# A graph network with two edge layers: vectors stored by component in all tables, fewer product columns, norm stream moved

### What is the reference?

```
h = relu(layernorm(x));  x = x + L0(h)      # first edge layer, residual on h inside
h = relu(layernorm(x));  x = x + L1(h)      # second edge layer, then feed-forward

L0, L1, per edge:
  s, v   = equivariant_layernorm(node)                    # 64 scalars, 32 x 3 vectors
  ms, mv = s[src] @ Ws_src + s[dst] @ Ws_dst,  the same for v, per component d
  w      = radial weights of the edge (224)               # L0: one product, L1: a small MLP
  ds, dv = tensor product of (ms, mv) with the edge direction y, weighted by w
  logits, values = linear maps of ds, dv                  # L0: gates and a second tensor product
  a      = softmax of the logits over the edges of one dst
  out    = segment_sum(a * values) @ projection
L1, per node (feed-forward):
  s2, v2 = equivariant_layernorm(x + out)
  fs, fv = (s2 @ f1_ws + f1_bs) * a0,  (v2 @ f1_wv) * a0
  x + out + (silu(fs[:128]) @ f2_ws + f2_bs,  (fv * sigmoid(fs[128:])) @ f2_wv) * a0
```

### What does the change do?

1. Columns of a node row go from vector-major (c, d) to component-major (d, c): x is reordered on the host before the launch and the result put back after it. With this order the three row blocks of the input weights reach only columns 0 to 127, 0 to 159, and 0 to 63 with 96 to 159; the third feed-forward block reaches 96 columns, the last 64. The products take those columns alone.
2. The steps of the first edge layer are unrolled (the second's were already).
3. In the second edge layer the remaining norm pieces are done ahead of the first tile of a step, the row factors of the next group begin after seven gaps of this step, the row sums of the group after it follow in the same stream, and one relu of ScalarE changes places with a scaling.

```diff
 # edges
-        LOOPED = range(DEPTH - 1, STEPS if layer == 0 else STEPS - 1)
         def run_steps(run, body):
             first = lambda g: kinds_at(g)[0] if kinds_at(g) else None
-            if layer == 1:
-                for g in range(STEPS + DEPTH - 1):
-                    body(groups(g, 0), units_before(g), kinds_at(g), g < STEPS - 1, first(g + 1))
-                return
-            for g in range(LOOPED.start):
-                body(groups(g, 0), units_before(g), kinds_at(g), True, first(g + 1))
-            with run.Fori(0, len(LOOPED)) as i:
-                body(groups(i, LOOPED.start), i * U + units_before(LOOPED.start), KINDS, True, KINDS[0])
-            for g in range(LOOPED.stop, STEPS + DEPTH - 1):
-                body(groups(g, 0), units_before(g), kinds_at(g), False, first(g + 1))
+            for g in range(STEPS + DEPTH - 1):
+                body(groups(g, 0), units_before(g), kinds_at(g), g < STEPS - 1, first(g + 1))
 # TensorE, kind A
-                        nc.tensor.matmul(o[:, 0:D], T0, l["in0"], start=True, stop=False)
-                        nc.tensor.matmul(o[:, 0:D], T1, l["in1"], start=False, stop=False)
-                        nc.tensor.matmul(o[:, 0:D], T2, l["in2"], start=False, stop=True)
+                        ends = o[:, 0:2 * 96].rearrange("p (n c) -> p n c", n=2)[:, :, 0:C0]
+                        nc.tensor.matmul(o[:, 0:D], T1, l["in1"], start=True, stop=True)
+                        nc.tensor.matmul(o[:, 0:P], T0, l["in0"], start=False, stop=True, skip_group_check=True)
+                        nc.tensor.matmul(ends, T2, l["in2"].rearrange("p (n c) -> p n c", n=2), start=False, stop=True, skip_group_check=True)
 # ScalarE, layer 1
+                            if norm and (kind, j) in RELU_AT[kinds] and kinds == "BA":
+                                relu(at["N"], RELU_AT[kinds][kind, j])
                             for n in VECTORS_AT[kinds].get((kind, j), ()):
                                 vectors(at["A"], n)
-                            if norm and (kind, j) in RELU_AT[kinds]:
+                            if norm and (kind, j) in RELU_AT[kinds] and kinds == "A":
                                 relu(at["N"], RELU_AT[kinds][kind, j])
 # VectorE, layer 1
-                    pieces = row_stats(t, 1)
+                    pieces, QUIET = row_stats(t, 1), 7
                     def body(at, base, kinds, norm, ahead):
                         nonlocal pieces
+                        gaps = 0
+                        def more():
+                            nonlocal gaps
+                            gaps += 1
+                            if gaps > QUIET:
+                                next(pieces, None)
+                        straight(pieces)
+                        if norm:
+                            pieces = row_factors(t, at["N"])
+                            if at["N"] + 1 < STEPS:
+                                pieces = chain(pieces, row_stats(t, at["N"] + 1))
                         for j in range(EG):
-                            if norm and j == 1:
+                            if kinds == "A" and j == EG - 1:
                                 straight(pieces)
-                                pieces = row_factors(t, at["N"])
-                            if norm and j == EG - 1 and at["N"] + 1 < STEPS:
-                                if kinds == "A":
-                                    straight(pieces)
-                                rest = row_stats(t, at["N"] + 1)
-                                for k in range(K // 2):
-                                    next(rest)
-                                pieces = chain(pieces, rest)
-                            tile(t, at, j, kinds, lambda: next(pieces, None))
+                            tile(t, at, j, kinds, more)
 # feed, TensorE
-                        nc.tensor.matmul(out, f0[:, slot, at], c["ov0"], start=True, stop=True)
+                        nc.tensor.matmul(out[:, 0:96], f0[:, slot, at], c["ov0"], start=True, stop=True)
                         nc.tensor.matmul(out[:, 0:C0], hid[:, slot, at], c["o"], start=False, stop=True, skip_group_check=True)
-                        nc.tensor.matmul(out[:, C0:D], f12[:, slot, at], c["ov12"], start=False, stop=True,
-                                         skip_group_check=True).then_inc(o_mm, 1)
+                        nc.tensor.matmul(out[:, 96:D], f12[:, slot, at], c["ov12"], start=True, stop=True).then_inc(o_mm, 1)
 # feed, ScalarE
-                                                    y[:, (at - 1) % YB, j, C0:D].rearrange("p (c d) -> p d c", d=3), ACT.Copy,
+                                                    y[:, (at - 1) % YB, j, C0:D].rearrange("p (d c) -> p d c", d=3), ACT.Copy,
```

More of the change, by code:

```diff
@@ L47 @@
 M0, M1 = 128, 64
-W0 = dict(in0=(P, D), in1=(P, D), in2=(P, D), beta0=(P, 1), beta1=(P, 1), beta2=(64, 1), gam0=(P, 1),
+W0 = dict(in0=(P, P), in1=(P, D), in2=(P, P), beta0=(P, 1), beta1=(P, 1), beta2=(64, 1), gam0=(P, 1),
           gam1=(P, 1), gam2=(64, 1), rad=(P, WN), first=(P, 160), second=(P, P), third=(P, P), svT=(C0, P), wg=(C0, C1),
           out0=(P, 96), out1=(P, 160), out2=(P, 96), out0r=(P, 1), out1r=(P, 1), out2r=(P, 1), root0=(P, 1), root1=(P, 1), root2=(64, 1), p0=(P, D), p1=(P, D), dot=(P, C0))
-W1 = dict(in0=(P, D), in1=(P, D), in2=(P, D), beta0=(P, 1), beta1=(P, 1), beta2=(64, 1), gam0=(P, 1),
-          gam1=(P, 1), gam2=(64, 1), mbias=(1, D), r1=(P, 64), r2=(P, 64), rad=(P, WN), rg1=(64, 1),
+W1 = dict(in0=(P, P), in1=(P, D), in2=(P, P), beta0=(P, 1), beta1=(P, 1), beta2=(64, 1), gam0=(P, 1),
+          gam1=(P, 1), gam2=(64, 1), mbias=(1, C0), r1=(P, 64), r2=(P, 64), rad=(P, WN), rg1=(64, 1),
           rbe1=(64, 1), rg2=(64, 1), rbe2=(64, 1), first=(P, P), second=(P, P), third=(P, P),
           p0=(P, D), p1=(P, D), dot=(P, C0), fill=(P, D))
-W2 = dict(s=(P, 2 * P), gs=(P, 1), b0=(65, 65), v=(P, P), gv=(P, 1), o=(M0, C0), ov12=(P, CV), ov0=(P, D))
+W2 = dict(s=(P, 2 * P), gs=(P, 1), b0=(65, 65), v=(P, P), gv=(P, 1), o=(M0, C0), ov12=(P, C0), ov0=(P, 96))
 W_ALL = dict(ident=(P, P), low=(P, P), cen0=(P, P), cen1=(P, P))
@@ L307, in _ @@
                 sp.wait_ge(vec, 2)
-                sp.dma_start(a["in2"][64:65], w["mrow0"]).then_inc(rows_in, 16)
-                sp.dma_start(b["in2"][64:65], w["mrow1"]).then_inc(rows_in, 16)
+                sp.dma_start(a["in2"][64:65, 0:C0], w["mrow0"]).then_inc(rows_in, 16)
+                sp.dma_start(b["in2"][64:65, 0:C0], w["mrow1"]).then_inc(rows_in, 16)
                 sp.wait_ge(rows_in, 32)
@@ L317, in _ @@
                     for k in range(3):
-                        last = nc.tensor.matmul(ps[0:1, n, 0:D], l[f"beta{k}"], l[f"in{k}"][0:64] if k == 2 else l[f"in{k}"], start=(k == 0), stop=(k == 2))
+                        rows = slice(0, 64 if k == 2 else P)
+                        last = nc.tensor.matmul(ps[0:1, n, 0:C0], l[f"beta{k}"], l[f"in{k}"][rows, 0:C0], start=(k == 0), stop=(k == 2))
                 last.then_inc(pe_done, 1)
@@ L325, in _ @@
                     for k in range(2):
-                        last = nc.tensor.matmul(ps[:, 3 + n, k * D:(k + 1) * D], w["all"][f"cen{k}"], l[f"in{k}"], start=True, stop=True)
+                        last = nc.tensor.matmul(ps[:, 3 + n, k * D:k * D + l[f"in{k}"].shape[1]], w["all"][f"cen{k}"], l[f"in{k}"], start=True, stop=True)
                 last.then_inc(pe_done, 1)
@@ L337, in _ @@
                 dve.wait_ge(pe_done, 1)
-                t.mark(v.tensor_copy(w["mrow0"], ps[0:1, 0, 0:D]))
-                t.mark(v.tensor_tensor(w["mrow1"], ps[0:1, 1, 0:D], b["mbias"], ALU.add))
+                t.mark(v.tensor_copy(w["mrow0"], ps[0:1, 0, 0:C0]))
+                t.mark(v.tensor_tensor(w["mrow1"], ps[0:1, 1, 0:C0], b["mbias"], ALU.add))
                 for k in range(3):
@@ L370, in _ @@
                     for k in range(2):
-                        t.mark(v.tensor_copy(l[f"in{k}"], ps[:, 3 + n, k * D:(k + 1) * D]))
+                        t.mark(v.tensor_copy(l[f"in{k}"], ps[:, 3 + n, k * D:k * D + l[f"in{k}"].shape[1]]))
                 v.tensor_scalar(c["s"], c["s"], c["gs"], None, ALU.mult).then_inc(ff_scaled, 1)
@@ L1300, in first_edges @@
                 def first_edges(at, base, kinds, norm, ahead):
[L1301 to L1305, removed]
+                    g = at["A"]
+                    t = Tick(dve, vec, 0, 0, ticks_before(g))
                     for j in range(EG):
@@ L1997, in build @@
         w["ident"], w["low"] = w["all"]["ident"], w["all"]["low"]
-        w["mrow0"], w["mrow1"] = sb("message_bias0", [1, D])[:], sb("message_bias1", [1, D])[:]
+        w["mrow0"], w["mrow1"] = sb("message_bias0", [1, C0])[:], sb("message_bias1", [1, C0])[:]
         flags = {n: sb(n, [P, T + EG], I32) for n in ("src", "dst", "row")}
@@ L2059, in value_rows @@
     for d in range(3):
-        out[:, SW + d * VW:SW + (d + 1) * VW, C0 + d::3] = pv.reshape(H, VW, C1)
```

(17 more changed lines are left out.)

### What did one profiled run look like?

How to read it: one execution, slowest core, us unless ns; L and a number is a source line. 1 busy time by engine, 2 the same in 40 slices (tenths; PEclk the granted TensorE clock), 3 DMA queues, 4 the chain that set the end, 5 groups by cost and what they waited for, 6 DMA issues and landing times. The chain is left out here.

```text
span 3368.4 us, 77921 instructions
## 1 busy us (share of the span) xinstructions
PE 2468.4 (73%) x16926; PEld 2167.2 (64%) x16926; DVE 2986.7 (89%) x15269; ACT 2202.5 (65%) x6676; POOL 1534.0 (46%) x1308
## 2 busy tenths in 40 slices
PE   1000699999999588874777777776476479999998
PEld 0000599999998577754666666665366457777776
DVE  7999799999999888867999999998888678888885
ACT  3888577777777344444666666665244378888885
POOL 1444555555553488874455544452377501111111
PEclk9999999999999799997999999998688889999999
DMA  4887433332331255541111111110255466666663
GB/s 175 323 320 299 140 94 94 94 95 86 95 94 60 38 70 68 69 59 50 48 51 51 51 49 48 50 51 26 100 165 162 123 182 148 160 146 160 146 144 52
DMA packets 156526, 373.64 MB, mean 111 GB/s; under 512 B 42298, under 2 KB 85338, under 8 KB 145552
## 3 DMA queue, kind: packets, MB, share of 16 engines
q1 hardware_dynamic: 66640, 249.49, 21.5%
q0 software_dynamic: 89664, 121.73, 19.6%
HBM read 210.91 MB, written 167.15 MB: 112 GB/s over the span
## 5 line engine op out<-in xcount | busy, mean ns | idle before, releaser
L939 PE MATMUL e_tp<-weights_all,e_normed 128*128 128x128 f32 x1176 | 202.6, 283 | 566.8 <-DMA e_normed<-table_g,dst 345.1
L939 PEld LDWEIGHTS e_tp<-weights_all,e_normed 128*128 128x128 f32 x1176 | 145.2, 150 | 607.6 <-issue 537.4
L992 ACT COPY e_turned<-e_tp 128x384 f32<-128x384 f32 x980 | 468.4, 478 | 75.9 <-PE e_tp L939 54.8
L1532 POOL DMA_INDIRECT out<-a_rows,row x196 | 310.5, 1584 | 131.9 <-ACT a_rows L1608 106.6
L1781 POOL DMA_DIRECT2D out<-f_o x98 | 83.5, 852 | 598.8 <-DVE f_o L1836 590.1
L912 POOL DMA_INDIRECT e_rows<-out,src x196 | 199.2, 1016 | 333.7 <-ACT weights_l L1031 149.1
L1608 ACT COPY a_rows<-a_out 128x160 f32<-128x160 f32 x394 | 115.7, 294 | 342.3 <-DMA out<-a_rows,row 185.9
L912 POOL DMA_INDIRECT e_normed<-table_g,src x196 | 201.7, 1029 | 245.9 <-PE e_tp L939 221.9
L1564 PE MATMUL a_out<-weights_l,a_turned 128*128 128x160 f32 x788 | 205.8, 345 | 133.5 <-ACT a_turned L1603 131.1
L1535 POOL DMA_INDIRECT table_agg<-a_rows,row x196 | 197.1, 1006 | 166.0 <-ACT a_rows L1608 119.6
L1564 PEld LDWEIGHTS a_out<-weights_l,a_turned 128*128 128x128 f32 x788 | 128.4, 204 | 191.1 <-ACT a_turned L1603 180.7
(11 more groups left out here) (319 smaller groups left out, 9901.7 us busy)
## 6 DMA issues: line engine op xcount, KB each, us to landing
n_x<-in_x SPq DMA_DIRECT2D x28, 1120.0 KB, 7.4
out<-n_x SPq DMA_DIRECT2D x28, 1120.0 KB, 4.1
table_g<-n_g SPq DMA_DIRECT2D x28, 1120.0 KB, 4.9
table_agg<-e_fill SPq DMA_DIRECT2D x49, 640.0 KB
q_x<-out SPq DMA_DIRECT2D x49, 640.0 KB
f_x<-out SPq DMA_DIRECT2D x49, 640.0 KB, 3.9
f_agg<-table_agg SPq DMA_DIRECT2D x49, 640.0 KB, 5.7
out<-f_o POOLq DMA_DIRECT2D x98, 320.0 KB
```

The costliest lines, as they stand in the source:

```text
L939: last = nc.tensor.transpose(tp[:, slot, c * P:(c + 1) * P], src[:, c * P:(c + 1) * P], w["ident"])
L992: nc.scalar.copy(turned[:, KINDS.index(kind), j % RING], tp[:, slot, 0:3 * P]).then_inc(tp_moved, 1)
L1532: dma = nc.gpsimd.indirect_dma_start(table, to, rows[:, i % EG], None, bounds_check=bound, oob_is_err=False, compute_op=ALU.add)
```

### How fast was the old version?

| | |
|---|---|
| time, median of 3 runs | 3371.01 us (3369.76 to 3374.76) |
| profiled execution | 3370.5 us, span 3368.4 us |
| busy PE / DVE / ACT / POOL | 73% / 89% / 65% / 46% of the span |
| first edge layer | about 370 to 1070 us |
| second edge layer | about 1570 to 2330 us |
| feed-forward | about 2690 us to the end |

### What was predicted before the run?

It took TensorE to bound feed-forward, TensorE and VectorE both nearly full in the first edge layer, VectorE leading in the second. 3371 - 38 (feed-forward) - 9 (first) - 13 (second) = 3311 us, range 3275 to 3345 us.

### Faster or slower?

The edit saved 2.3% of the run time.

The kernel takes 3293.38 us (median of 4 runs, 3291.54 to 3297.01) against 3370.53 us before (median of 4 runs): a ratio of 0.9768, 95% interval 0.9753 to 0.9782, so 77 us less. The profiled execution took 3294.43 us, its span is 3292.4 us.

The account below looks back on a forecast made before the run.

Parts of the forecast that it names:

- its three terms: Savings forecast for three stretches: 38 us in feed-forward, 9 us in the first edge layer, 13 us in the second.
- Feed-forward, the price of a column: Closing feed-forward stage: 0.72 ns per output column, so 138 ns per row tile and 54 us of TensorE work dropped.
- Feed-forward, the share that reaches the end: Feed-forward: about two thirds of TensorE's 54 us reach the end, 38 us, as VectorE and ScalarE have little idle.
- First layer, columns and limit: First edge layer: 64 columns fewer save TensorE 92 ns per tile, 18 us; VectorE's 2.4% idle allows at most 16.
- The step that failed is the halving: First edge layer: of TensorE's 18 us, capped at 16 us by VectorE's idle share, 9 us were taken.
- First layer, the loop: First edge layer: unrolling the loop counted as nothing, since TensorE shows no gap it could close.
- Second layer, the mechanism: Second edge layer: moved norm pieces let ScalarE's relus start without waiting for row sums; 13 us gained.
- A third of the wait: Second edge layer: 13 us, a third, taken against waits of 31 us for the message copy and 7 for gathered rows.
- The feared stall: VectorE stands 2 us in each of 49 second-layer steps, about 98 us, giving about 3422 us; slower had chance 0.04.

### Why the time came out inside the range, and where the sum was wrong

The main cause of the measured 77 us is the moved norm stream of VectorE in the second edge layer. With the whole old order of the norm put back the kernel took 3334.28 us instead of 3293.38, and that layer 819.9 us instead of 784.2, about its length before (818.8). With ScalarE's one moved relu alone put back the kernel stayed fast, at 3285.37 us, so it is VectorE's stream that gains. Next come the narrower message products in the first edge layer (19.7 us of that layer, undone alone), the narrower output products in feed-forward (11.8 us), and unrolling the first layer's steps (7.7 us).

The prediction named these places and the direction, and its total, 60 us, was near. But its three terms were 38, 9 and 13 us for feed-forward, first and second layer, and they measured 13.7, 26.5 and 34.6 us. One was 24 us too large, the others 17 and 22 us too small. That the total held is luck: the errors cancelled in good part.

- **Feed-forward, the price of a column.** The prediction divided each group's busy time by its count (233, 207 and 164 ns for 160, 96 and 64 columns), took 0.72 ns per column from that, and got 138 ns per row tile. In the timeline the six output instructions of a row tile took 0.72 us before and 0.67 us after: 50 ns. Cutting the middle product further, from 64 to 16 columns, left them at 0.67 us and the stage at 645 us. So at 96 columns and below an instruction here costs 0.11 us on average whatever its width, and only the step from 160 to 96 saved anything. The likeliest reason is the weight load: every output instruction brings its own 128 x 128 weights, and those loads follow each other evenly, a pair every 0.22 us. The Trainium skill says of such streams (TensorE: Matmul & The Clock Gate, section Back-to-back issue gap) that the spacing "is set by *both* ops", the weight load and the product. In its section LDWEIGHTS (loading the stationary operand) the Trainium skill gives columns / 1.2 ns, an estimate of 107 ns for 128, and the 0.11 us of this trace agrees. No run here changed the load itself. Pipelined instructions overlap, so a group's busy time depends on its neighbours: the unchanged product of 64 columns rose from 164 to 180 ns. The Trainium skill (Perfetto Trace Analysis, section Identifying the Most-Contended Engine) says that matmul busy time is no good measure of how close one is to the roofline, because pipelined instructions look smaller in the trace. In this trace a price per column taken from it misled too: 138 ns reckoned, 50 ns measured.
- **Feed-forward, the share that reaches the end.** Two thirds were expected because VectorE and ScalarE had only 10 and 12% idle. PE's busy time fell by 22.9 us and the end came 13.7 us earlier, 60%. In number this step held; the size of the term was off. In the changed kernel TensorE stands idle 9.3 us in 400 before the first output product, against 2.7 before, nearly all of it for VectorE's `f_o`. That VectorE's and ScalarE's load holds back the rest was not tested further.
- **First layer, columns and limit.** The prediction put the narrower products at 92 ns per tile, 18 us, for TensorE, and took half of it because VectorE was idle for only 2.4%, at most 16 us. The 18 us were right: undone alone, the narrower products cost 19.7 us, and an ordinary tile in TensorE's timeline went from 3.59 to 3.50 us. A product of 160 columns, two instructions, takes 0.27 us there and one of 128 columns 0.22 us, so 128 columns lie just at the floor of 0.11 us each and nothing of the cut was lost. The step that failed is the halving. With the loop kept, the narrower products alone took the layer from 726.1 to 707.3 us, 18.8 us, more than VectorE's idle time was said to allow. VectorE only became fuller (497.6 of 500 us), and its busy time in the layer was no fixed load either: 695.8 us before, 689.4 us in that run.
- **First layer, the loop.** It was counted as nothing because TensorE showed no gap, and that step failed: unrolling gave 7.7 us. The delay was there, counted as busy. At every turn of the loop between 420 and 1000 us the tile took 0.15 us longer in TensorE's timeline (3.74 instead of 3.59 us with wide products, 3.65 instead of 3.50 with narrow ones); over all 47 turns that is 7 us. Which engine's work at the turn holds the product up stays open.
- **Second layer, the mechanism.** The prediction had ScalarE's relus freed from waiting for the row sums. That wait grew, from 32.2 to 67.7 us. What shrank is ScalarE's wait for the row factors, which VectorE finished too late in each step: 87.6 to 13.7 us. The message copy stands behind that work in ScalarE's program, and VectorE's wait for the copy went from 45.3 to 16.2 us. Two runs that differ in VectorE's stream alone, both with ScalarE's old order, show the same: the old stream gave waits of 101.8 us for the row factors and 45.4 us for the copy and a layer of 819.9 us, the new one 20.7, 6.1 and 770.7 us. A third of the wait was expected to go; nearly two thirds went, and VectorE's idle time fell by 27.8 us. The remaining 6.8 us are VectorE instructions that took less busy time; why was not tried. Nor was it separated whether the earlier start of the row factors or the block of four row sums that no longer stands among them does more, so which part of the stream gains stays open.
- **What was missed inside the change.** The relu that changed places costs: with ScalarE's order alone as before the kernel took 3285.37 us, against 3294.7 us on the same chip for a kernel with the second layer as changed, and the layer itself 770.7 us against 779.2 in the profiled runs.
- **The feared stall** of 2 us in every step did not come: VectorE's wait for gathered rows is 9.3 us in the layer, against 6.6 before.

### What carries over to other kernels?

Price a narrower matmul by the spacing of starts in the timeline, not by busy time over count, and look for the width below which the spacing stops falling; past it columns are free. When two engines wait for each other in a ring, ask which wait comes first: here the wait to cut was ScalarE's for a late VectorE factor, and VectorE's own wait for ScalarE was only its echo. Where two engines are both nearly full, the idle share of the second is no cap on what a cut on the first can give: compare the spacing of tiles in the first engine's timeline instead. The same spacing, taken over a loop's turns, shows a delay that the busy share hides.

### What did the runs show of the hardware that was not expected?

A float32 product is two instructions, each with its own weight load, and with 128 x 128 weights they stood 0.11 us apart on average at 16, 64 and 96 columns, though the profile records each load as 192 ns long. A product of 512 columns took 0.43 us per instruction (starts 0.86 us apart for the pair, at the full granted clock). A turn of the loop over the first layer's steps held TensorE up by 0.15 us and was counted as busy there. The loop's register work appears in VectorE's queue, not in its busy time: 752 entries of 69 ns and 94 of 65 ns. ScalarE's scaling of 96 elements fell from 414 to 363 ns when its input was read contiguously instead of with a stride of three, and that bought about 2 us at the end.
